# Attention and routed experts on one core: weights laid out by the host, the first splits and several places moved, attention times values one step later for three of four group pairs

**Profiler page.** How to read it: one execution, slowest core, us unless ns; L and a number is a source line. 1 busy time by engine, 2 the same in 40 slices (tenths; PEclk the granted TensorE clock), 3 DMA queues, 4 the chain that set the end, 5 groups by cost and what they waited for, 6 DMA issues and landing times.

```text
span 760.6 us, 28623 instructions
## 1 busy us (share of the span) xinstructions
PE 672.7 (88%) x7125; PEld 586.0 (77%) x7126; DVE 589.6 (78%) x1838; ACT 566.5 (74%) x1539; POOL 569.1 (75%) x711
## 2 busy tenths in 40 slices
PE   3499899899998998999898894599999999999995
PEld 2377777777777777777676773499999999999994
DVE  1489999999999999999999994366666666666663
ACT  3378888888888888888888773377777777777772
POOL 4655878878788787878878646278878788788786
PEclk9999999999999999999999996699999999999998
DMA  2876756465574655646465651245555555555553
GB/s 52 203 180 169 207 138 166 129 155 151 133 178 125 149 141 147 164 124 168 128 146 154 168 150 54 63 65 73 69 66 69 70 68 71 63 69 69 63 70 39
DMA packets 105676, 88.76 MB, mean 117 GB/s; under 512 B 12440, under 2 KB 90912, under 8 KB 105632
## 3 DMA queue, kind: packets, MB, share of 16 engines
q1 hardware_dynamic: 80960, 68.95, 35.9%
q0 software_dynamic: 24096, 19.03, 19.0%
q10 hardware_dynamic: 576, 0.27, 0.1%
HBM read 51.87 MB, written 36.32 MB: 116 GB/s over the span
## 4 chain that ended last, share of the span: by engine, by line
PE 47%; issue 14%; DVE 13%; DMA 10%; POOL 9%; SPq 3%; DVEq 1%; ACT 1%; POOLq 0%; ACTq 0%
PE psS L1150 8%; PE psT L1150 8%; PE psR L1162 7%; PE psQ L1162 7%; DMA kp<-qk_parts 5%; DVE pT L834 4%; PE psO L1023 3%; PE psQ L1057 3%; DMA qk_parts<-parts 3%; PE psS L999 3%; DVE nmax L795 3%; PE psT L1008 2%; SPq L470 2%; POOL routed_rows L579 2%; DMA out<-yw,xr 1%
## 5 line engine op out<-in xcount | busy, mean ns | idle before, releaser
L631 POOL DMA_INDIRECT out<-yw,xr x136 | 211.4, 1554 | 66.5 <-issue 30.0
L651 ACT ACTIVATE ex<-psS,nmax 128x256 f32<-128x256 f32 x512 | 215.4, 476 | 54.2 <-DVE nmax L795 48.6
L795 DVE TENSOR_REDUCE nmax<-psS 128x2 f32<-128x512 f32 x256 | 174.1, 680 | 34.9 <-PE psS L999 34.1
L579 POOL DMA_INDIRECT routed_rows<-rows,posi x128 | 127.1, 993 | 61.5 <-issue 27.9
L834 DVE SCALAR_TENSOR_TENSOR pT<-adj_in,psT 128x512 f32<-128x512 f32 x256 | 171.4, 670 | 0.6 <-PE psT L1008 0.6
L1008 PE MATMUL psT<-ident,ex 128*128 128x128 f32 x1024 | 156.2, 275 | 0.0
L961 DVE TENSOR_SCALAR hT<-psT,b1T 128x128 f32<-128x128 f32 x272 | 83.0, 347 | 83.0 <-PE psT L1150 80.8
L1008 PEld LDWEIGHTS psT<-ident,ex 128*128 128x128 f32 x1024 | 121.0, 142 | 5.1 <-DVE pT L834 0.9
L999 PE MATMUL psS<-kp,qp 96*128 96x256 bf16 x512 | 99.7, 276 | 22.1 <-DMA kp<-qk_parts 18.7
L1023 PE MATMUL psO<-pT,vaug 128*32 128x128 f32 x2048 | 82.6, 279 | 25.7 <-DVE pT L834 25.1
L735 ACT ACTIVATE hT<-psS,b1T 128x128 f32<-128x128 f32 x272 | 83.7, 358 | 8.9 <-issue 5.5
(11 more groups left out here) (157 smaller groups left out, 1121.4 us busy)
## 6 DMA issues: line engine op xcount, KB each, us to landing
qk_parts<-parts SPq DMA_DIRECT2D x32, 384.0 KB, 2.7
xr<-routed_rows SPq DMA_DIRECT2D x136, 65.0 KB, 2.0
adj_in<-in_adj_t SPq DMA_DIRECT2D x32, 256.0 KB, 3.4
qp<-qk_parts SPq DMA_DIRECT2D x32, 192.0 KB
kp<-qk_parts SPq DMA_DIRECT2D x32, 192.0 KB
xin<-in_x SPq DMA_DIRECT2D x32, 128.0 KB, 3.5
qp<-qk_parts SPq DMA_DIRECT2D x32, 128.0 KB
kp<-qk_parts SPq DMA_DIRECT2D x32, 128.0 KB
```

What stands on the lines that cost most here:

```text
L579: g.indirect_dma_start(xs, bass.IndirectOffsetOnAxis(ap=posi[:, q, k:k + 1], axis=0), rows[:, q, c, s, :], None).then_inc(s_sc[q], DMA)
L631: g.indirect_dma_start(out, bass.IndirectOffsetOnAxis(ap=xr[:, v, D:D + 1].bitcast(U32), axis=0), yw[:, v, :], None, compute_op=ALU.add).t ...
L651: ins = s.activation(ex[:, m % 2, j * N:(j + 1) * N], psS[:, m % 2, j * N:(j + 1) * N], ACT.Exp, bias=nmax[:, m % 4, j:j + 1])
L795: v.tensor_reduce(nmax[:, (m + 2) % 4, :], psS[:, m % 2, :].rearrange("p (j k) -> p j k", j=2), AX.X, ALU.max, negate=True).then_inc(s_max, 1)
```

**Timings so far.**

| | before |
|---|---|
| median of three executions | 763.81 us |
| profiled execution: its own time / its span | 762.36 us / 760.6 us |
| busy share of the span: TensorE, VectorE, ScalarE, GpSimd | 88%, 78%, 74%, 75% |
| VectorE busy between 200 and 400 us | 95.79 and 96.18 of each 100 us |
| GpSimd busy between 200 and 400 us | 82.28 and 80.22 of each 100 us |
| first scores of the first batch begin | 26.54 us |
| VectorE's `pT`, 128x512 f32 | 670 ns |
| layer norm powers and shifts of one batch on GpSimd, first of them to end of the last (first batch) | 3.96 to 5.55 us |

**Reference program.**

```python
def _L0_gnn_ref(node_state, adjacency, Wq, Wk, Wv, Wo, bo):   # 32 batches, 256 nodes, 128 wide, 8 heads of 16
    q = split_heads(node_state @ Wq.T)
    k = split_heads(node_state @ Wk.T)
    v = split_heads(node_state @ Wv.T)
    scores = jnp.einsum('bhqd,bhkd->bhqk', q, k) / math.sqrt(HEAD_DIM)
    scores = scores + jnp.log(adjacency + 1e-06)[:, None, :, :]
    attn = jax.nn.softmax(scores, axis=-1)
    out = jnp.einsum('bhqk,bhkd->bhqd', attn, v)
    out = out.transpose(0, 2, 1, 3).reshape(b, n, HIDDEN)
    return out @ Wo.T + bo

def _L0_ffn_ref(x, Wg, bg, W1, b1, W2, b2):                   # 8 experts of 512 hidden, the best 2 of each row
    gate_scores = jnp.einsum('bsd,ed->bse', x, Wg) + bg
    topk_scores, topk_idx = jax.lax.top_k(gate_scores, K)
    topk_probs = jax.nn.softmax(topk_scores, axis=-1)
    combine = jnp.sum(topk_probs[..., None] * jax.nn.one_hot(topk_idx, E, dtype=x.dtype), axis=-2)
    for e in range(E):
        h = jax.nn.relu(jnp.einsum('bsd,hd->bsh', x, W1[e]) + b1[e])
        y = jnp.einsum('bsh,dh->bsd', h, W2[e]) + b2[e]
        out = out + combine[..., e:e + 1] * y

x = x + _L0_gnn_ref(_layernorm(x, axis=-1), adj, ...)
x = x + _L0_ffn_ref(_layernorm(x, axis=-1), ...)
```

**Modification.** It does six things. (1) The host lays out Wq, Wk, Wv, Wo and Wg transposed (and q and k by depth), so that one DMA brings the four, and the transposes on TensorE with four of their copies on VectorE are gone; the gate weight and the two bias loads are issued one body later with a semaphore of their own. (2) For the first batch, VectorE makes the second and third bf16 parts in place of GpSimd, and ScalarE's queue issues the three `kp` loads in place of SyncE's. (3) The first layer norm's statistics move from steps 1 and 3 of body b (for batch b+3) to steps 5 and 7 (for batch b+4), and GpSimd's power and shifts go from behind the routing scatters to the front of its body. (4) `possel` moves from step 7 of one body to step 0 of the next. (5) TensorE's attention times values for the step pairs (0,1), (2,3), (4,5) move from steps 2, 4, 6 to steps 3, 5, 7; the pair (6,7) stays in step 0 of the next body. (6) Waits follow these.

```diff
--- before.py
+++ after.py
@@ -112,7 +112,7 @@
         return (self.word >> (3 * (u + off + 1))) & 7
 
 
-def adj_moe_kernel(nc, x, adj_t, Wq, Wk, Wv, Wo, bo, Wg, bg, W1t, b1t, W2t, b2, out):
+def adj_moe_kernel(nc, x, adj_t, Wt, bo, Wgt, bg, W1t, b1t, W2t, b2, out):
     NB, N, D = x.shape
     E = b2.shape[0]
     F = W1t.shape[1] // E
@@ -166,9 +166,7 @@
         adj_eps = sb("adj_eps", [P, 1])
         warm = sb("warm", [P, 1])
         iota_e = sb("iota_e", [P, E])
-        w_raw = sb("w_raw", [P, 4, P])
         wT = sb("wT", [P, 4, P])
-        wg_raw = sb("wg_raw", [E, D])
         wgT = sb("wgT", [P, E])
         bo_bc = sb("bo_bc", [P, D])
         bg_bc = sb("bg_bc", [P, E])
@@ -269,7 +267,7 @@
         s_w = sem("s_w")
         s_wl = sem("s_wl")
         s_b = sem("s_b")
-        s_wt = sem("s_wt")
+        s_wb = sem("s_wb")
         s_wts = sem("s_wts")
         s_dc = sem("s_dc")
         s_xin = [sem(f"s_xin{p}") for p in range(2)]
@@ -431,11 +429,12 @@
         @block.sync
         def _(sp):
             def small_weights():
-                for k, w in enumerate((Wq, Wk, Wv, Wo)):
-                    sp.dma_start(w_raw[:, k, :], w).then_inc(s_w, DMA)
-                sp.dma_start(wg_raw[:, :], Wg).then_inc(s_w, DMA)
-                sp.dma_start(bo_bc[:, :], bo.unsqueeze(0).broadcast_to([P, D])).then_inc(s_w, DMA)
-                sp.dma_start(bg_bc[:, :], bg.unsqueeze(0).broadcast_to([P, E])).then_inc(s_w, DMA)
+                sp.dma_start(wT[:, :, :], Wt.rearrange("p (k o) -> p k o", k=4)).then_inc(s_w, DMA)
+
+            def gate_and_bias():
+                sp.dma_start(wgT[:, :], Wgt).then_inc(s_wb, DMA)
+                sp.dma_start(bo_bc[:, :], bo.unsqueeze(0).broadcast_to([P, D])).then_inc(s_wb, DMA)
+                sp.dma_start(bg_bc[:, :], bg.unsqueeze(0).broadcast_to([P, E])).then_inc(s_wb, DMA)
 
             def body(b, i, par):
                 if has(b, 4, NB):
@@ -446,6 +445,8 @@
                     sp.dma_start(chunks(xin[:, q, :]), batch_of(x_v, b + 4)).then_inc(s_xin[q], DMA)
                 if isinstance(b, int) and b == -4:
                     small_weights()
+                if isinstance(b, int) and b == -3:
+                    gate_and_bias()
                 if has(b, 1, NB):
 
                     _, q = use(i, par, 1)
@@ -467,6 +468,8 @@
                         rows_n = slice(row, row + n * HD)
                         row += n * HD
                         for dst, at in ((qp, 0), (kp, 2 * PARTS - n)):
+                            if isinstance(b, int) and b == -2 and dst is kp:
+                                continue
                             sp.dma_start(dst[rows_n, q], src[at * HD:(at + n) * HD]).then_inc(s_pack[q], DMA)
                 if has(b, -2, NB):
 
@@ -566,6 +569,14 @@
                                padrow[:, :, 0:D]).then_inc(s_sur, DMA)
 
             def body(b, i, par):
+                if has(b, 3, NB):
+
+                    _, q = use(i, par, 3)
+                    ge_apart(pool, s_ln, b + 4)
+                    link(g.tensor_scalar(var_e[:, :], mv[:, q, :, 1], LN_EPS, None, ALU.add))
+                    link(g.tensor_tensor(rstd[:, q, :], var_e[:, :], neg_half[:, :], ALU.pow))
+                    link(g.tensor_tensor(shift[:, q, :], mv[:, q, :, 0], rstd[:, q, :], ALU.mult))
+                    g.tensor_tensor(shift[:, q, :], shift[:, q, :], minus1[:, :], ALU.mult).then_inc(s_rstd, 1)
                 if has(b, -3, NB):
 
                     h, q = use(i, par, -3)
@@ -578,19 +589,13 @@
                             k = c * SLOTS + s
                             g.indirect_dma_start(xs, bass.IndirectOffsetOnAxis(ap=posi[:, q, k:k + 1], axis=0),
                                                  rows[:, q, c, s, :], None).then_inc(s_sc[q], DMA)
-                if has(b, 3, NB):
-
-                    h, q = use(i, par, 3)
-                    ge_apart(pool, s_ln, b + 4)
-                    link(g.tensor_scalar(var_e[:, :], mv[:, q, :, 1], LN_EPS, None, ALU.add))
-                    link(g.tensor_tensor(rstd[:, q, :], var_e[:, :], neg_half[:, :], ALU.pow))
-                    link(g.tensor_tensor(shift[:, q, :], mv[:, q, :, 0], rstd[:, q, :], ALU.mult))
-                    g.tensor_tensor(shift[:, q, :], shift[:, q, :], minus1[:, :], ALU.mult).then_inc(s_rstd, 1)
                 if isinstance(b, int) and b == -1:
                     later_constants()
-                if has(b, 2, NB):
+                if has(b, 2, NB) and has(b, 1, NB):
 
                     h, q = use(i, par, 2)
+                    if isinstance(b, int) and b == -1:
+                        pool.wait_ge(s_parts, 1)
                     pool.wait_ge(s_qk, b + 3)
                     link.count(g.tensor_tensor(halves(rest), halves(qk), part_of(q, 0), ALU.subtract))
                     link(g.tensor_tensor(part_of(q, 1), halves(qk), part_of(q, 0), ALU.subtract))
@@ -600,7 +605,7 @@
 
                     h, q = use(i, par, 3)
                     if isinstance(b, int) and b == -3:
-                        pool.wait_ge(s_w, DMA * 7)
+                        pool.wait_ge(s_wb, DMA * 3)
                     pool.wait_ge(s_xin[q], DMA * (h + 1))
                     g.tensor_tensor(chunks(x1[:, tile_span((b + 3) * NC, NC)]), chunks(xin[:, q, :]),
                                     bo_bc[:, :].unsqueeze(1).broadcast_to([P, NC, D]), ALU.add).then_inc(s_xb, 1)
@@ -697,6 +702,16 @@
                             ins = s.activation(xn[:, q, c * D:(c + 1) * D], xin[:, q, c * D:(c + 1) * D], ACT.Identity,
                                                bias=shift[:, q, c:c + 1], scale=rstd[:, q, c:c + 1])
                         ins.then_inc(s_xn, 1)
+                    if m == 5 and isinstance(b, int) and b == -1:
+
+                        act.wait_ge(s_store[0], DMA)
+                        row = 0
+                        for n in PRODUCTS:
+                            src = parts_dram[0].rearrange("s (d h) t -> (s d) h t", h=HEADS)
+                            at = 2 * PARTS - n
+                            act.dma_start(kp[row:row + n * HD, 0],
+                                          src[at * HD:(at + n) * HD]).then_inc(s_pack[0], DMA)
+                            row += n * HD
                     if m == 6 and has(b, -2, NB):
                         act.wait_ge(s_top, b - 1)
                         for c in range(NC):
@@ -756,18 +771,19 @@
             link = Chain(dve, s_dc, s_waited)
 
 
-            def by_depth(k):
-                return wT[:, k, :].rearrange("p (d h) -> p h d", h=HEADS), \
-                    psS[:, 0, k * P:(k + 1) * P].rearrange("p (h d) -> p h d", h=HEADS)
-
             def small_weights():
-                dve.wait_ge(s_wt, 1)
-                v.tensor_copy(psX[:, N:N + E], iota_e[:, :]).then_inc(s_wts, 1)
-                v.tensor_scalar(*by_depth(0), float(HD) ** -0.5, None, ALU.mult).then_inc(s_wts, 1)
-                v.tensor_copy(*by_depth(1)).then_inc(s_wts, 1)
-                v.tensor_copy(wT[:, 2:4, :].rearrange("p k o -> p (k o)"), psS[:, 0, 2 * P:4 * P]).then_inc(s_wts, 1)
-                v.tensor_copy(wgT[:, :], psX[:, 0:E]).then_inc(s_wts, 1)
-                dve.wait_ge(s_w, DMA * 7)
+                dve.wait_ge(s_w, DMA)
+                v.tensor_scalar(wT[:, 0, :], wT[:, 0, :], float(HD) ** -0.5, None, ALU.mult).then_inc(s_wts, 1)
+
+            def split_first():
+
+                dve.wait_ge(s_qk, 1)
+                link.count(v.tensor_tensor(halves(rest), halves(qk), part_of(0, 0), ALU.subtract))
+                link(v.tensor_tensor(part_of(0, 1), halves(qk), part_of(0, 0), ALU.subtract))
+                v.tensor_tensor(part_of(0, 2), halves(rest), part_of(0, 1), ALU.subtract).then_inc(s_parts, 1)
+
+            dve.wait_ge(s_const, 1)
+            v.tensor_copy(psX[:, N:N + E], iota_e[:, :]).then_inc(s_wts, 1)
 
             def gate_bias():
 
@@ -784,10 +800,10 @@
 
 
                 for m in range(GR):
-                    end, last, tail, front = has(b, -3, NB), has(b, -2, NB), has(b, -1, NB), has(b, 3, NB)
+                    end, last, tail, front = has(b, -3, NB), has(b, -2, NB), has(b, -1, NB), has(b, 4, NB)
                     _, qe = use(i, par, -3)
                     _, q2 = use(i, par, -2)
-                    h3, q3 = use(i, par, 3)
+                    h4, q4 = use(i, par, 4)
                     G = b * GR + m
                     if m + 2 < GR and has(b, 0, NB) or m + 2 >= GR and has(b, 1, NB):
 
@@ -799,6 +815,10 @@
                         link.after()
                         link.count(v.tensor_tensor(rows[:, qe, :, 1, D + 1:D + 2], rows[:, qe, :, 0, D + 1:D + 2],
                                                    egap[:, :].unsqueeze(2), ALU.mult))
+                        dve.wait_ge(s_rin, b - 2)
+                        link.count(v.tensor_tensor(possel[:, :, :, :], onehot[:, :, :, :],
```

(47 more changed lines are left out.)

**Forecast.** The prediction took VectorE to bound the attention stage, busy 95.8 us of 100. From 763.8 us it subtracted 5 us at the start and 6.5 us in the attention stage, giving 752.3 us; it predicted 752 us, range 744 to 761.

**After the run.** New time over old: 1.0109, so slower.

The changed kernel took 771.18 us (median of four executions, 769.79 to 773.87) against 763.75 us before (a fourth execution of the kernel before took 759.95 us): ratio 1.0109, 95% interval 1.0077 to 1.0141. It is slower by about 1.1%, where 1.5% faster was forecast.

A forecast was written before the change was run, and what follows sets the result against it.

The forecast's parts named there:

- an attention stage shorter by 6.5 us: Attention stage: 60% of 2.8 us per 100 goes, over 400 us, giving 6.5 us.
- 60% of 2.8 us: Attention stage: share expected to go of the 2.8 us per 100 in which VectorE's maximum waits for scores.
- The start: Kernel start, before the attention stage: shorter chain of waits, counted as 5 us.
- the weights without transposes: Start: laid-out weights let TensorE begin on the normalised first batch at about 6.5 us in place of 9.25.
- VectorE's splits: Start: first batch's splits on VectorE take about 0.7 us each against 1.15, saving some 1.3 us.
- the second queue: Start: two queues issuing the loads save about 1 us more.
- VectorE bounds it, and its work stays the same: Attention stage: VectorE is busy 95.8 us of 100 and sets the time; its work is unchanged.
- the idle 4.2 us of 100: Attention stage: VectorE's idle time, about 2.8 us of it the maximum waiting for scores.
- The scores stand behind values that wait for pT: Attention stage: values wait for pT 11.4 us in 200; one step later, pT is already done.
- The kp loads: Attention stage: 3.6 us of waits in 200; kp comes earlier, splits no longer behind the 1.6 us power chain.
- The way to the other side: Steps 5 to 7: crowding makes VectorE or TensorE 0.5 us late in 32 bodies, 16 us, 768 us; slower 0.06.

**Why the prediction was wrong.**

The forecast was 752 us, from a start shorter by 5 us and an attention stage shorter by 6.5 us; 771.18 us came, with the start 4.0 us shorter and 25 bodies of the attention stage 12.3 us longer. (60% of 2.8 us in each of four stretches of 100 us is 6.7, not 6.5; the miss does not come from that.) The main cause of the loss is the new place of the first layer norm's statistics on VectorE, steps 5 and 7 of each body instead of 1 and 3. Moved alone on the kernel before, with GpSimd's powers at the front of its body, they made it slower by a ratio of 1.0150 (1.0095 to 1.0205); put back in the changed kernel with those powers, they made it 759.95 us, faster than before by a ratio of 0.9928 (0.9903 to 0.9952). With GpSimd's powers alone put back the ratio was 1.0167 and the body of a batch stayed at 13.91 us, so it is VectorE's part that lengthens the body.

**The start: right in kind, a little less than forecast.** The forecast counted 5 us from the weights without transposes, VectorE's splits and the second queue. TensorE began on the first batch at 6.48 us, as forecast. The first scores came 4.2 us earlier (22.30 instead of 26.54 us), and the first batch's `posn` (the ranks of its rows among their experts, written once per body) 4.0 us earlier. GpSimd reached the second batch's splits at 20.13 us instead of 27.26, but VectorE then stood 2.80 us, until 37.45 us, for the load of x that the moved statistics need. VectorE's splits took the 0.7 us each that were estimated from `pT`; the first of them in the timeline of the changed kernel:

```profile
10.91 0.69 DVE L781 TENSOR_TENSOR rest<-qk,parts 128x512 f32<-128x512 f32 x1 [1.16 <-ACT parts L692]
```

**"VectorE bounds it, and its work stays the same": the step that failed.** It was read as if only the idle 4.2 us of 100 could change, and only downwards. VectorE was busy for 95.8 us of 100 without being the bound all through the body. One cycle ran through both engines. VectorE sets its length from a maximum in the middle of the body (that of step 6 in the changed kernel, of step 5 in the kernel before) to `pT` of step 7; TensorE sets it from the values of the last pair to the scores of that maximum in the next body. Work of VectorE in TensorE's half was nearly free, and in its own half it costs almost its full length. The statistics are 0.72 us of work, 0.48 us of sums in steps 1 and now 5, and 0.24 us of aggregation in steps 3 and now 7. With them in the new place VectorE's half was 7.16 us, and 6.63 us with them put back, so it grew by about the 0.48 us; on the kernel before it grew from 8.07 to 8.58 us with this part moved alone. The aggregation stands behind the last `pT` and added at most the 0.1 us by which TensorE's half grew. The undisturbed body (one without a wait for `kp`) grew by 0.60 to 0.63 us; VectorE's busy share fell to 91.4%, with its wait for scores at 14.6 us in 200 instead of 5.5. An unchanged sum of work says nothing about an operation that changes its place in the cycle.

**"The scores stand behind values that wait for pT": the wait was real, and worth nothing.** With the three products moved later alone the kernel took 763.37 us against 764.37, ratio 0.9988 (0.9968 to 1.0008). TensorE stood less at the values (8.8 us in 200 instead of 11.4), but the last pair keeps its place in step 0, and there it still waited 0.6 us in each body. VectorE's wait for scores rose from 5.5 to 8.3 us, and the undisturbed body grew by 0.17 us. So 60% of the 2.8 us per 100 did not go: nothing did. Why that body grew by 0.17 us was not isolated.

**The kp loads: gone from the waits, without a gain.** The forecast laid that gain to GpSimd's powers no longer standing ahead of the splits. The wait was gone in the changed kernel also with the powers put back, so their order was not needed for it: bodies of 13.9 us leave the load enough time. Where the body was short again (13.28 us, statistics and powers put back), the wait came back with 3.7 us in 200; with the values moved alone and the same body it was 0.7 us. In the kernel before, the mean body (13.44 us) was 0.33 us above the undisturbed one (13.11), and 0.24 us of that is this wait (3.6 us in some 15 bodies), which is why a body longer by 0.80 us cost only 0.49 us in the mean, 12.3 us in 25 bodies.

**The way to the other side had the right mechanism.** It named statistics and values crowded into steps 5 to 7, 0.5 us in each body and 768 us. The mean body lost 0.49 us, and all of it came back with statistics and powers put back (13.44 us). That this equals the 0.5 us is in part luck: the undisturbed body lost 0.80 us, and the shorter wait for `kp` hid the rest. The way was given a chance of 6%, though the profile of before had the signs of this cycle: VectorE idle for 0.34 us ahead of the maximum of step 5, with no idle time from there to the end of `pT` in step 7 but one of 0.15 us, and TensorE idle for 0.76 us at the last pair's values.

**The row that looked like the cause was not.** The new wait of the ranking products for the one-hot was 12.1 us in 200. With the one-hot computed ahead of the statistics it fell to 4.3 us, and the body by only 0.14 us, as TensorE then waited for `pT` in the same VectorE half (7.5 us more, at the transposes and the last values).

**A cost at the start that nobody counted.** With statistics and powers moved alone on the kernel before, the first batch's `posn` came 3.4 us later. The statistics of batch b+4 now wait for its load of x, which SyncE issues in the same body. Of the chain of waits of that kernel, 0 to 75 us:

```profile
22.70 3.83 DMA xin<-in_x
...
26.62 0.49 DVE stats L850 x2
...
50.98 4.97 DMA xin<-in_x
...
56.04 0.12 DVE stats L850
```

In the kernel before, VectorE has no wait for x between 20 and 75 us; here it is 18.4 us in three waits (most of the longest, 15.8 us, lies where it would have waited for the first scores in any case). Between 200 and 400 us no such wait is left. That this wait makes the 3.4 us is what the chain suggests; no run isolates it. With the values put back in the changed kernel the first `posn` came 3.1 us later than in the changed kernel; that chain passes the same loads, and why it is later stays open.

**What to carry to other kernels.**

When two engines are both above 90% busy in a pipelined loop, find where each of them waits for the other, and mark which stretch of the body each one sets; a small operation belongs in the stretch in which its engine waits, not where its result fits the order of the program. Before a wait is counted as a gain, follow what the freed engine waits for next; here removing 2.6 us of waiting in 200 left the time the same, and removing 7.8 us took 0.14 us off a body of 13.91. A body of very constant length (here 13.91 us nearly throughout) is a sign that a cycle between engines sets it, and comparing its halves in two traces gave the cost to about a tenth of a microsecond. When an operation is moved to work on a later batch, check also when the load that it reads is issued.

**What the runs showed of the hardware.**

The same operation on VectorE, `possel` (the positions picked by the one-hot; 32 elements per partition, both inputs in SBUF), took between 184 and 696 ns from 200 to 400 us in the kernel before, and 176 to 190 ns in the changed kernel, where it stands in step 0 of the next body. Kernel before, timelines near 258 and 299 us:

```profile
258.14 0.73 POOL L605 TENSOR_TENSOR x<-xin,bo_bc 128x256 f32 x1
258.27 0.65 DVE L886 TENSOR_TENSOR possel<-onehot,posn 128x32 f32<-128x32 bf16 x1
...
298.30 0.72 POOL L605 TENSOR_TENSOR x<-xin,bo_bc 128x256 f32 x1
...
299.29 0.71 POOL L612 TENSOR_TENSOR rstd<-var,neg_half 128x2 f32<-128x2 f32 x1
299.38 0.19 DVE L886 TENSOR_TENSOR possel<-onehot,posn 128x32 f32<-128x32 bf16 x1
```

Where it begins while GpSimd adds the bias (256 elements per partition), it ends at 258.92 us, 0.05 us after GpSimd's operation; where that addition was over at 299.02 us, it takes 0.19 us, although GpSimd's power of two elements per partition was under way. The Trainium skill, SBUF — State Buffer, "Who interferes with whom", states that a VectorE instruction with two SBUF inputs contends with a GpSimd instruction that reads SBUF. The trace agrees with that for the long addition (0.65 against 0.19 us) and shows no hold for the power of two elements. The place in the body is not what matters: with statistics and powers alone moved, `possel` keeps its place in step 7 but begins after the bias addition has ended (at 212.90 us, the addition having ended at 211.78 us), and took 153 to 162 ns. The shorter `possel` bought nothing in the body; it stands behind `pT` of step 7, outside VectorE's half of the cycle. With the values moved alone, where it is still slow, and with the whole change but the statistics, where it is fast, the undisturbed body is 13.28 us.
